# A graph network on one core: operands of VectorE's sums in PSUM in two passes, and transposes in two halves

## What was changed

In the gate-out pass the constant rows `v_out` and `v_in` are no longer copied to SBUF: they stay in a PSUM bank of their own, `pv`, where TensorE formed them, and VectorE's 16 sums a group read them there. The bank comes from `px`, which is cut from 1,024 to 512 columns, so that the normalised rows are transposed and copied out in two halves of four tiles, the first half between the two halves of the gate products. ScalarE copies the halves in the slot of their own group. In the last pass the bias row is copied once to PSUM, and VectorE's bias sum reads it there.

```diff
@@ Gates
-        self.v = {k: sb(f"v_{k}", [P, 2 * D], F32) for k in ("in", "out")}
...
-        for k in ("out", "in"):
-            link(dve.tensor_copy(self.v[k][:, :], pc[k]))
...
-        pe.wait_ge(self.s_d2, 11)
+        pe.wait_ge(self.s_d2, 9)
@@ gate_out
-        pG, px = ps("pG", [P, J, 2 * D], F32), ps("px", [P, GN], F32)
-        pc = {k: pG[:, 2 * i, :] for i, k in enumerate(("out", "in", "own"))}
+        pG, px = ps("pG", [P, J, 2 * D], F32), ps("px", [P, GH], F32)
+        pv = ps("pv", [P, 2, 2 * D], F32)
+        pc = {"out": pv[:, 0, :], "in": pv[:, 1, :], "own": pG[:, 0, :]}
...
-                    stores_b=[(nx, node_rows(m.N))], ready_b=lambda wait, g: wait(s_nx, g + 2))
+                    stores_b=[(nx, node_rows(m.N))], ready_b=lambda wait, g: wait(s_nx, g * H + H + 1))
...
@@ gate_out, TensorE
-                        for j in range(J):
-                            c = slice(j * P, (j + 1) * P)
-                            pe.matmul(pG[:, j, :], fT[par][:, c], w.M["own"][:, :], start=True, stop=False)
-                            last = pe.matmul(pG[:, j, :], aT[par][:, c], w.M["out"][:, :], start=False, stop=True)
-                        last.then_inc(s_pG, 1)
-                        pe.wait_ge(s_nT, g + 1)
-                        pe.wait_ge(s_nx, g + 1)
-                        transposes(pe, px, nT[par], m.ident, range(J)).then_inc(s_px, 1)
+                        for k in range(H):
+                            for j in HALVES[k]:
+                                c = slice(j * P, (j + 1) * P)
+                                pe.matmul(pG[:, j, :], fT[par][:, c], w.M["own"][:, :], start=True, stop=False)
+                                last = pe.matmul(pG[:, j, :], aT[par][:, c], w.M["out"][:, :], start=False, stop=True)
+                            if k == H - 1:
+                                last.then_inc(s_pG, 1)
+                            else:
+                                pe.wait_ge(s_nT, g + 1)
+                            pe.wait_ge(s_nx, g * H + k + 1)
+                            transposes(pe, px, nT[par], m.ident, HALVES[k]).then_inc(s_px, 1)
@@ gate_out, VectorE
-                            last = dve.scalar_tensor_tensor(out=v[:, j, :], in0=w.v["out"][:, :],
+                            last = dve.scalar_tensor_tensor(out=v[:, j, :], in0=pv[:, 0, :],
...
-                            last = dve.scalar_tensor_tensor(out=v[:, j, :], in0=w.v["in"][:, :],
+                            last = dve.scalar_tensor_tensor(out=v[:, j, :], in0=pv[:, 1, :],
@@ gate_out, ScalarE
-                            act.wait_ge(s_px, g - 1)
+                            act.wait_ge(s_px, g * H - H)
...
-                    if b:
-                        act.wait_ge(s_px, b[0] + 1)
-                        t.wait_free(act, "b", *b)
-                        act.copy(nx[b[1]][:, :], px[:, :]).then_inc(s_nx, 1)
+                        t.wait_free(act, "b", *a)
+                        for k in range(H):
+                            act.wait_ge(s_px, g * H + k + 1)
+                            act.copy(nx[par][:, k * GH:(k + 1) * GH], px[:, :]).then_inc(s_nx, 1)
@@ gcn_last
-        pn = ps("pn", [P, J, D], F32)
+        pn, pb = ps("pn", [P, J, D], F32), ps("pb", [P, D], F32)
...
-                        dve.tensor_tensor(v3(xt[par]), v3(xt[par]), b[:, None, :].to_broadcast([P, J, D]),
+                        dve.tensor_tensor(v3(xt[par]), v3(xt[par]), pb[:, None, :].to_broadcast([P, J, D]),
...
+                dve.tensor_copy(pb[:, :], b[:, :]).then_inc(s_pb, 1)
                 e.first(dve, rc)
+                dve.wait_ge(s_pb, 1)
```

More of the change, by code:

```diff
@@ L1831, in gcn_last @@
         agg = [ps(f"agg{p}", [P, GN], F32) for p in range(2)]
-        pn = ps("pn", [P, J, D], F32)
+        pn, pb = ps("pn", [P, J, D], F32), ps("pb", [P, D], F32)
         e = Edges(sc, m, "fwd", source, W_NODE, None, agg)
         own, aggS, xt, xo = ([sb(f"{n}{p}", [P, GN], F32) for p in range(2)] for n in ("own", "aggS", "xt", "xo"))
-        s_ev, s_pn, s_x, s_xb, s_order = (sem(n) for n in ("ev", "pn", "x", "xb", "order"))
+        s_ev, s_pn, s_x, s_xb, s_pb, s_order = (sem(n) for n in ("ev", "pn", "x", "xb", "pb", "order"))
         t = Traffic(sc, e, own=[(own, node_rows(source))],
```

## The program it belongs to

```python
# gated layer; x is the batch-normalised input
feat_in, feat_out = x @ W_in + b_in, x @ W_out + b_out
a_in = segment_sum(feat_in[src] * iw[:, None], dst, n)
a_out = segment_sum(feat_out[dst] * ow[:, None], src, n)
f = concatenate((a_in, a_out), axis=1) @ Wg_in + bg_in
f_i, f_n = split(f, 2, axis=1)
b_z, b_h = split(x @ Wg_out, 2, axis=1)
gate, new = sigmoid(f_i + b_z), tanh(f_n + b_h)
out = new + gate * (x - new)

# last GCN layer
h = h @ W2
out = x + segment_sum(h[src] * norm[:, None], dst, n) + b2
```

## The kernel as it stood

| | |
|---|---|
| median of 3 | 6596.49 us (6595.43 to 6599.3) |
| profiled execution, its own time | 6618.69 us |
| its span | 6617.0 us |
| busy: TensorE, VectorE, ScalarE, GpSimd | 5301.4, 4190.1, 2898.3, 4697.2 us |
| mean granted TensorE clock | 0.893 of full speed |
| gate-out pass, first sums of the first to the last group | 3521.5 to 4137.1 us |
| last pass, bias sum of the first to the last group | 6022.1 to 6600.6 us |

### Profiler output for the unedited kernel

How to read it: one execution, slowest core, us unless ns; L and a number is a source line. 1 busy time by engine, 2 the same in 40 slices (tenths; PEclk the granted TensorE clock), 3 DMA queues, 4 the chain that set the end, 5 groups by cost and what they waited for, 6 DMA issues and landing times. The chain is left out here.

```text
span 6617.0 us, 108425 instructions
## 1 busy us (share of the span) xinstructions
PE 5301.4 (80%) x25729; PEld 3606.2 (54%) x25729; DVE 4190.1 (63%) x15189; ACT 2898.3 (44%) x6470; POOL 4697.2 (71%) x4402
## 2 busy tenths in 40 slices
PE   6888888265999899977777999799867767776776
PEld 4555555154666555545446777566545555554554
DVE  8999999276566444446667998688834334343444
ACT  5676676186677522224442222477723222321000
POOL 4888888733777577757766776677667767776776
PEclk9999999687999999988888999899978778787877
DMA  1000000165899798868775665688744434444555
GB/s 40 3 3 3 3 3 3 34 241 224 298 363 360 283 312 312 306 247 276 276 258 182 210 211 194 240 297 300 280 134 143 140 121 143 139 146 150 181 175 154
DMA packets 355623, 1222.81 MB, mean 185 GB/s; under 512 B 102862, under 2 KB 110432, under 8 KB 329908
## 3 DMA queue, kind: packets, MB, share of 16 engines
q1 hardware_dynamic: 216724, 982.46, 40.6%
q0 software_dynamic: 138784, 239.18, 14.5%
HBM read 597.10 MB, written 623.29 MB: 184 GB/s over the span
## 5 line engine op out<-in xcount | busy, mean ns | idle before, releaser
L731 POOL DMA_INDIRECT gath<-table_a,slots_fwd x1323 | 1322.6, 1000 | 496.2 <-issue 356.6
L731 POOL DMA_INDIRECT gath<-table_b,slots_fwd x882 | 910.2, 1032 | 327.3 <-issue 248.7
L731 POOL DMA_INDIRECT gath<-typed,slots_fwd x882 | 867.9, 984 | 372.2 <-issue 251.4
L282 POOL DMA_INDIRECT meta_fwd<-pay_fwd,idx x400 | 491.0, 1227 | 184.2 <-issue 183.3
L731 POOL DMA_INDIRECT gath<-table_b,slots_rev x441 | 489.6, 1110 | 172.3 <-issue 132.6
L282 POOL DMA_INDIRECT meta_rev<-pay_rev,idx x400 | 490.4, 1226 | 121.9 <-issue 121.9
L456 ACT ACTIVATE hotw<-hotc,part_fwd 125x128 bf16<-125x128 bf16 x1200 | 393.9, 391 | 341.7 <-DVE hotc L367 340.1
L477 PE MATMUL p_weights<-hot,hotw 125*128 125x392 bf16 x2400 | 466.7, 331 | 17.7 <-ACT hotw L456 2.0
L418 DVE CUSTOM_DVE_ANT_0 junk<-p_rank,hot 125x392 f32<-125x392 f32 x800 | 418.0, 559 | 31.1 <-PE p_rank L477 27.7
L826 PE MATMUL gcn_agg<-gcn_onehot,gath 128*128 128x128 f32 x1568 | 290.6, 311 | 169.1 <-DMA gath<-table_b,slots_fwd 86.1
L1820 ACT ACTIVATE gcn_h<-gcn_hb,dinv 128x128 f32<-128x128 f32 x784 | 239.7, 388 | 371.6 <-DVE gcn_hb L1796 360.0
(11 more groups left out here) (327 smaller groups left out, 13089.6 us busy)
## 6 DMA issues: line engine op xcount, KB each, us to landing
typed<-gcn_first_tab SPq DMA_DIRECT2D x49, 2048.0 KB
typed<-rgcn_first_tab SPq DMA_DIRECT2D x49, 2048.0 KB
gate_sums<-gate_out_u SPq DMA_DIRECT2D x49, 1024.0 KB
gated_u<-gate_sums SPq DMA_DIRECT2D x49, 1024.0 KB, 7.0
table_a<-dense_a SPq DMA_DIRECT2D x49, 512.0 KB, 2.7
x_state<-dense_x SPq DMA_DIRECT2D x49, 512.0 KB, 3.6
gcn_first_xt<-x_state SPq DMA_DIRECT2D x49, 512.0 KB
x_state<-gcn_first_xo SPq DMA_DIRECT2D x49, 512.0 KB
```

Of the source, the lines that this page charges most:

```text
L282: pool.indirect_dma_start(m.meta[s][:, :], bass.IndirectOffsetOnAxis(ap=idx[:, at:at + 1], axis=0), pay[s][:, c * UN + u, :], None).then_i ...
L731: pool.indirect_dma_start(self.m.gath[par][k][:, :], None, self.table, bass.IndirectOffsetOnAxis(ap=at, axis=0)).then_inc(self.s_gath[par] ...
```

## Expected

The prediction took GpSimd's gathers to bound both passes, with VectorE next in the gate-out pass; 27 us there, 25 us in the last pass and copies under 1 us summed to 52 us, shaded a little to 6548 us (6515 to 6582).

## Timing with the edit

Change in run time: -1.0%.

The changed kernel takes 6533.65 us (median of 5, 6518.24 to 6541.44) against 6596.49 us before: ratio 0.9895, 95% interval 0.9881 to 0.9909, so 63 us or 1% faster.

| first to last eviction of the sums, us | before | after |
|---|---|---|
| gate-out pass | 3510.3 to 4125.2: 614.9 | 3498.9 to 4059.8: 560.9 |
| last pass | 6009.5 to 6596.6: 587.1 | 5940.4 to 6495.0: 554.6 |
| all the rest of the span | 5415.0 | 5401.0 |

The account below looks back on a forecast made before the run.

Parts of the forecast that it names:

- gate-out term: Gate-out pass: quicker gathers leave VectorE setting about 12.3 us a group, saving 0.55 us x 49 = 27 us.
- last-pass term: Last pass: half of the gathers' 1.0 us a group excess comes off, 0.5 us x 49 = 25 us.
- The gathers set the pace: Both changed passes: GpSimd's gathers set the pace; in the gate-out pass they and the gaps between take 607 us.
- sums with two SBUF operands stretch them: Gate-out pass: a gather takes 1.20 us beside a VectorE sum from SBUF, 0.94 us beside one reading PSUM.
- the pace that VectorE would then set: Gate-out pass: with the gathers out of the way, VectorE sets about 12.3 us a group; groups start 12.8 us apart before.
- 1.6 us to take: Gate-out pass: gather excess of 1113 less 940 ns, times 9, is 1.6 us a group, not all to be had.
- The transposes in halves: Gate-out pass: four transposes precede the last gate product, perhaps 0.5 us later; no added instruction, and TensorE's slack absorbs it.
- the way to end slower: Gate-out pass: gathers don't quicken and VectorE waits 0.5 us in each of 49 groups; about 6620 us; slower has chance 0.04.
- Copies left out: The two copies that the change leaves out save under 1 us.
- VectorE's sums as dear with a PSUM operand: Gate-out pass: a VectorE sum with one PSUM operand costs as much, so VectorE's own work stays as long.

## Looking back

### Why the prediction was right

It said faster, 6548 us (6515 to 6582); 6533.65 us was measured. A gather below is one issue of an indirect DMA by GpSimd, nine a group. The cause that it named is the one that the runs show. The total came out near with a gate-out term 13 us too small and a last-pass term 4 us too large, and the first of these hides a cost that it had put at nothing. Its steps:

- **The gathers set the pace, and sums with two SBUF operands stretch them: right.** This is the main cause of the 63 us. An added VectorE sum of 1.2 us a group in the last pass cost 27 us when both operands lay in SBUF and nothing when one lay in PSUM (6587.17 against 6560.11 us), the gathers going from 979 to 1036 ns. In the changed kernel the mean gather of the gate-out pass fell from 1113 to 1000 ns, that of the last pass from 1053 to 986, and of the gathers begun in one of the 16 sums or in the bias sum, 195 of 268 took over 1.00 us before and none of 282 after. The Trainium skill, "SBUF — State Buffer", section "Who interferes with whom", states that a VectorE instruction with two SBUF inputs contends with a GpSimd instruction that reads SBUF. These runs agree. The same section says of a probe that tensor_tensor was not seen stalling DMA, and infers that this is because descriptor generation needs the write interface; here, for indirect DMAs, a tensor_tensor did stall them, by 1.05 us in one gather (1.99 instead of 0.94), and the measurement decides.
- **27 us for the gate-out pass: too little, 40 us measured** with that part alone (6556.52 us, 0.9939). The term that was mis-sized is the pace that VectorE would then set. I put it at 12.3 us a group by taking the 27.5 us of idle time in front of its slot copy, 0.56 us a group, off 12.8 us, with its busy time as it was. The group is 11.76 us: VectorE's idle time went from 0.98 to 0.26 us a group, and its busy time from 11.77 to 11.50 us. Of these 0.27 us its sixteen sums, 4 to 5 ns shorter each, explain under 0.1 us; about 0.16 us is in the wide one-hot row and the slot copy, which overlap where no wait lies between them. The gathers' excess fell by 1.0 us a group, where the prediction had 1.6 us to take.
- **25 us for the last pass: right,** 21 us with that part alone (6575.32 us, 0.9968). As expected, only a part of the excess went: 67 of the 113 ns, and 46 stayed (986 ns over a floor of 940). Before, 26.3 of the 46.7 us of excess of the pass belonged to gathers begun in the bias sum; after, nearly all of the 18.2 us belong to gathers begun in the one-hot rows.
- **The transposes in halves put the last gate product later by about 0.5 us, and TensorE's slack absorbs it: wrong by itself, though not in the sum.** With the gate rows left in SBUF the halves alone cost 28 us (6623.96 us, 1.0047). That is near the 6620 us that I had named as the way to end slower, but by another way than the wait of 0.5 us in each group that I had given for it: VectorE waited 6.8 us for the last gate product in 41 groups, while the gathers went to 1139 ns on average, against 1051 to 1110 in four traces with the old gate-out pass, as the sums with two SBUF operands held them longer (67.7 us in all, against 36.9 to 59.4). With the rows in PSUM those sums hold no gather, and the wait for the product is 0.6 us in 550 us of the pass. TensorE is busy 467 of 470 us there, so its slack is not what took the wait away; what did was not tried.
- **Copies left out under 1 us, VectorE's sums as dear with a PSUM operand: right** (0.43 and 0.42 us for the two copies; the sums 478 and 480 ns before, 473 and 476 after).

After the change GpSimd is at work or between issues all the time, VectorE is idle 0.26 of 11.76 us a group and TensorE 0.6%. VectorE waits for no other engine there, and one gather a group is still held 0.5 us by VectorE's wide one-hot row, so VectorE is the likelier pace, as the prediction had it; which of the three holds the pass was not tried.

### What to carry to other kernels

Where GpSimd issues indirect DMAs back to back and they set the pace, look at the longest and the mean of its issues, not at their median: the price of VectorE's neighbours is in the tail. An operand of VectorE that stays the same and is already in PSUM, or can be put there once, is worth a bank if the same instruction otherwise reads two tensors from SBUF; VectorE pays nothing for it. Moving work within a group changes how the gathers meet such instructions and can cost time, as the transposes in halves did by themselves. The gain ends at the next engine's pace, and that is best read as its busy time over the number of groups, not as one of its waits.

### What the runs showed of the hardware

- A gather that begins while a VectorE sum of two SBUF tensors is running ends 0.81 to 0.82 us after that sum ends (all 42 that began 0.04 to 1.04 us into a bias sum of 1.22 us in the kernel before); one that begins within 0.01 us of the start of the sum, or before it, takes its 0.94 us through it, and the sum is then up to 0.05 us longer. With short sums back to back (0.41 us apart) a single gather took up to 2.96 us inside the pass, and 4.62 us at its end, behind a wide one-hot row and the eight sums that followed.
- So the same code can run at different pace by how the two fall together: the unchanged gate-out pass took 614.9, 606.6, 610.2 and 585.3 us in four profiled executions (gathers at 1110, 1091, 1101 and 1051 ns, in sum 73.8, 65.2, 69.5 and 47.5 us over 0.94 us each: the passes differ by what the gathers do). With the rows in PSUM it took 560.9 and 563.6.
- One-hot rows of 1,024 columns, with only one SBUF tensor as input beside a column of scalars, hold a gather up as well: after the change all 47 gathers that began in one in the gate-out pass were held (1.45 us beside one that began at 3813.26 and took 0.81 us, the gather again ending 0.81 us after it).
